# Differential self-attention in a decoder layer: the last block of keys is added to the partial sums of the softmax, one pair of maps by GpSimd and one by VectorE

**Profiler page.** How to read it: one execution, slowest core, us unless ns; L and a number is a source line. 1 busy time by engine, 2 the same in 40 slices (tenths; PEclk the granted TensorE clock), 3 DMA queues, 4 the chain that set the end, 5 groups by cost and what they waited for, 6 DMA issues and landing times.

```text
span 1469.5 us, 20034 instructions
## 1 busy us (share of the span) xinstructions
PE 1332.6 (91%) x6891; PEld 776.2 (53%) x6891; DVE 990.5 (67%) x1582; ACT 783.4 (53%) x1035; POOL 713.5 (49%) x365
## 2 busy tenths in 40 slices
PE   8999988888888888889989778999998999999996
PEld 6777433333333333337767554444443478888885
DVE  7666677877778777745675768888887285444343
ACT  4221466667666666665676365677765523232331
POOL 4333366676776766651121115655666966601011
PEclk9999799999999999999999898999999999999998
DMA  7463212323222221132563646778774337010100
GB/s 275 173 244 130 79 51 66 84 81 87 68 75 79 59 70 55 59 135 103 193 226 147 186 138 183 191 221 248 213 224 143 125 132 292 1 58 0 58 29 29
DMA packets 95277, 184.08 MB, mean 125 GB/s; under 512 B 15300, under 2 KB 17732, under 8 KB 94664
## 3 DMA queue, kind: packets, MB, share of 16 engines
q1 hardware_dynamic: 95176, 182.77, 39.4%
HBM read 113.24 MB, written 68.42 MB: 124 GB/s over the span
## 4 chain that ended last, share of the span: by engine, by line
PE 36%; issue 29%; DVE 13%; POOL 11%; ACT 7%; DMA 3%; SPq 0%; POOLq 0%; ACTq 0%; DVEq 0%
PE self_ps_o L1688 7%; PE self_ps_s L1640 6%; DVE self_neg_max L2098 6%; PE self_ps_t L91 5%; POOL cross_partial L841 4%; PE self_ps_s L91 4%; PE self_ps_t L1663 3%; PE self_ps_t L1673 2%; ACT self_probs L1856 2%; PE self_ps_t L1677 2%; PE self_ps_o L549 1%; PE self_ps_o L91 1%; POOL cross_out L848 1%; PE self_ps_t L1766 1%; POOL f_down_lo L899 1%
## 5 line engine op out<-in xcount | busy, mean ns | idle before, releaser
L2098 DVE TENSOR_REDUCE self_neg_max<-self_ps_s 128x1 f32<-128x512 f32 x512 | 322.9, 683 | 114.4 <-PE self_ps_s L1640 114.3
L1856 ACT ACTIVATE self_probs<-self_ps_t 128x1024 f32<-128x1024 f32 x256 | 248.5, 1022 | 110.0 <-PE self_ps_t L1663 107.2
L2000 POOL TENSOR_TENSOR self_partial<-self_probs 128x1024 f32<-128x1024 f32 x64 | 156.8, 2469 | 158.2 <-ACT self_probs L1856 158.2
L1640 PE MATMUL self_ps_s<-self_k_stack,self_q_stack 48*128 48x512 f32 x512 | 175.8, 445 | 37.1 <-DVE self_neg_max L2098 30.2
L929 DVE TENSOR_REDUCE cross_minima<-self_ps_s 128x32 f32<-128x512 f32 x256 | 162.5, 681 | 22.1 <-PE self_ps_s L520 16.6
L1688 PE MATMUL self_ps_o<-self_probs,self_v 128*32 128x512 f32 x1024 | 140.7, 622 | 24.3 <-DVE self_first L2128 12.6
L2000 POOL TENSOR_TENSOR self_partial<-self_partial,self_probs 128x1024 f32<-128x1024 f32 x64 | 157.4, 2480 | 3.3 <-ACT self_probs L1856 2.2
L703 ACT ACTIVATE cross_probs<-self_ps_t 128x1024 f32<-128x1024 f32 x128 | 125.6, 1021 | 50.9 <-PE self_ps_t L543 48.9
L1640 PEld LDWEIGHTS self_ps_s<-self_k_stack,self_q_stack 48*128 48x128 f32 x512 | 77.4, 193 | 123.4 <-DVE self_neg_max L2098 112.7
L91 PE MATMUL self_ps_t<-f_y_hi,f_up_hi 128*128 128x512 f32 x352 | 137.4, 390 | 0.5 <-DVE f_y_lo L995 0.5
L91 PE MATMUL self_ps_t<-f_y_lo,f_up_hi 128*128 128x512 f32 x352 | 137.0, 389 | 0.0
(11 more groups left out here) (287 smaller groups left out, 2665.3 us busy)
## 6 DMA issues: line engine op xcount, KB each, us to landing
self_q_stack<-scratch_q SPq DMA_DIRECT2D x192, 64.0 KB, 2.2
self_k_stack<-scratch_k SPq DMA_DIRECT2D x192, 64.0 KB, 2.2
cross_q_stack<-scratch_cq SPq DMA_DIRECT2D x48, 256.0 KB, 5.0
cross_k_stack<-scratch_ck SPq DMA_DIRECT2D x48, 256.0 KB, 6.9
scratch_q<-parts SPq DMA_DIRECT2D x8, 1024.0 KB, 4.0
scratch_k<-parts SPq DMA_DIRECT2D x8, 1024.0 KB, 4.0
scratch_ck<-m_parts SPq DMA_DIRECT2D x16, 512.0 KB, 2.8
scratch_cq<-m_parts SPq DMA_DIRECT2D x16, 512.0 KB, 2.8
```

The lines of the kernel that those rows point to most:

```text
L1640: pe.matmul(bank[:, :], q_stack[rows, h % SLOTS, pair, n * P:(n + 1) * P], k_stack[rows, h % SLOTS, pair, :], start=True, stop=True).then_ ...
L1856: act.activation(probs[:, st % PB, 2 * pair:2 * pair + 2, :], slot[:, :, :], ACT.Exp, scale=SCALE).then_inc(turn_read, 1)
L2000: pool.tensor_tensor(total, former if c == 1 else total, probs[:, st % PB, heads, :], ALU.add).then_inc(added, 1)
L2098: dve.tensor_reduce(neg_max[:, h % 2, col:col + 1], bank[:, :], AX_X, ALU.max, negate=True).then_inc(scores_read, 1)
```

**Timings so far.**

| | before |
|---|---|
| time, median of 3 runs | 1473.33 us (1470.82 to 1480.43) |
| time of the profiled execution | 1471.3 us |
| its span in the profile | 1469.5 us |
| TensorE busy | 1332.6 us, 91% |
| VectorE busy | 990.5 us, 67% |
| ScalarE busy | 783.4 us, 53% |
| GpSimd busy | 713.5 us, 49% |
| busy between 400 and 500 us: TensorE, VectorE, ScalarE, GpSimd | 86.21, 77.79, 65.73, 72.63 us |
| granted clock between 400 and 500 us | 0.98 |

**Reference program.**

```python
q1, q2 = (q[:, :, :, 0], q[:, :, :, 1])
k1, k2 = (k[:, :, :, 0], k[:, :, :, 1])
scale = HD ** (-0.5)
s1 = jnp.einsum('bthd,bshd->bhts', q1, k1) * scale
p1 = jax.nn.softmax(s1, axis=-1)
o1 = jnp.einsum('bhts,bshd->bthd', p1, v)
s2 = jnp.einsum('bthd,bshd->bhts', q2, k2) * scale
p2 = jax.nn.softmax(s2, axis=-1)
o2 = jnp.einsum('bhts,bshd->bthd', p2, v)
lam = lam1 - lam2 + LAMBDA_INIT
attn = o1 - lam * o2
rms = jax.lax.rsqrt(jnp.mean(attn * attn, axis=-1, keepdims=True) + EPS)
```

**Patch.** GpSimd adds a fifth time in each group: the fourth block of keys of the first two maps. VectorE adds the fourth block of the other two maps, after its reads of the first step of the next group. TensorE makes the sums from `self_partial` alone. The waits count the fifth add and a new semaphore for that of VectorE.

```diff
--- before.py
+++ after.py
@@ -1199,6 +1199,9 @@
         bias_in = [sem(f"bias_in{n}") for n in range(SLOTS)]
         scores_ready, scores_read, turned_hi = sem("scores_ready"), sem("scores_read"), sem("turned_hi")
         turn_ready, turn_read, added = sem("turn_ready"), sem("turn_read"), sem("added")
+        last_added = sem("last_added")
+
+        ADDS = 5
         products_done, inverse_done, output_read = sem("products_done"), sem("inverse_done"), sem("output_read")
         diff_done, squares_done, rms_done = sem("diff_done"), sem("squares_done"), sem("rms_done")
         out_done, out_stored = sem("out_done"), [sem(f"out_stored{n}") for n in range(2)]
@@ -1368,7 +1371,8 @@
                   (rotated_ready, NTURNS * B), (hi_done, NTURNS * B), (lo_done, NTURNS * B), (v_done, TT * B),
                   (parts_out[0], DMA * NTURNS * B // 2), (parts_out[1], DMA * NTURNS * B // 2),
                   (centred_w, len(CENTRED)), (centred_out, DMA * len(CENTRED)), (means_done, len(CENTRED)),
-                  (turned_hi, NH), (diff_done, NH // 2), (squares_done, NH // 2), (rms_done, NH // 2), (added, 4 * NH),
+                  (turned_hi, NH), (diff_done, NH // 2), (squares_done, NH // 2), (rms_done, NH // 2), (added, ADDS * NH),
+                  (last_added, NH),
                   (const_in, 2 * DMA), (consts_set, 1), (ones_set, 2), (w3_hi_done, len(PIECES3)),
                   (w3_lo_done, len(PIECES3)), (consts3_in, 4 * DMA)]
         spent += [(each, len(range(n, len(order), len(ring)))) for n, each in enumerate(ring_full)]
@@ -1666,16 +1670,13 @@
 
                 def sums(h):
                     bank = turn_free(("sums", h))[:, 0, :]
-                    exp_done(pe, TT * h + TT - 1, 1)
                     if h == 0:
                         pe.wait_ge(consts_set, 1)
-                    for u in range(4):
-                        pe.matmul(bank[HW * u:HW * (u + 1), :], ones[:, :], probs[:, (TT * h + TT - 1) % PB, u, :],
-                                  start=True, stop=False)
-                    pe.wait_ge(added, 4 * (h + 1))
+                    pe.wait_ge(added, ADDS * (h + 1))
+                    pe.wait_ge(last_added, h + 1)
                     for u in range(4):
                         mm = pe.matmul(bank[HW * u:HW * (u + 1), :], ones[:, :], partial[:, h % 2, u, :],
-                                       start=False, stop=True)
+                                       start=True, stop=True)
                     mm.then_inc(turn_ready, 1)
 
                 def product(h, c):
@@ -1850,8 +1851,9 @@
                             if st >= PB and pair == 0:
                                 h, c = divmod(st - PB, TT)
                                 act.wait_ge(products_done, pv_at["pv", h, c] + 1)
-                                if c < TT - 1:
-                                    act.wait_ge(added, 4 * h + (2 if c < 2 else 4))
+                                act.wait_ge(added, ADDS * h + (2, 2, 4, 5)[c])
+                                if c == TT - 1:
+                                    act.wait_ge(last_added, h + 1)
                             slot = ready(("exp", st, pair))
                             act.activation(probs[:, st % PB, 2 * pair:2 * pair + 2, :], slot[:, :, :], ACT.Exp,
                                            scale=SCALE).then_inc(turn_read, 1)
@@ -1986,16 +1988,17 @@
                     pool.tensor_tensor(rotated[:, n % 2, S:2 * S], products[:, n % 2, 2, :],
                                        products[:, n % 2, 3, :], ALU.add).then_inc(rotated_ready, 1)
                 for h in range(NH):
-                    for c in (1, 2):
-                        for pair in range(2):
+                    for c in (1, 2, 3):
+
+                        for pair in range(2 if c < 3 else 1):
                             st = TT * h + c
                             heads = slice(2 * pair, 2 * pair + 2)
                             total = partial[:, h % 2, heads, :]
                             exp_done(pool, st, pair)
                             if c == 1 and h >= 2:
                                 pool.wait_ge(turn_ready, turn_at["sums", h - 2] + 1)
-                            if c == 2:
-                                pool.wait_ge(added, 4 * h + pair + 1)
+                            if c > 1:
+                                pool.wait_ge(added, ADDS * h + 2 * (c - 2) + pair + 1)
                             former = probs[:, (st - 1) % PB, heads, :]
                             pool.tensor_tensor(total, former if c == 1 else total, probs[:, st % PB, heads, :],
                                                ALU.add).then_inc(added, 1)
@@ -2119,6 +2122,13 @@
                         dve.wait_ge(head_out[i % RING], DMA * (i // RING))
                     dve.tensor_copy(head_parts[:, i % RING, 0, :].bitcast(F32R), centred[:, i % DEPTH, :]
                                     ).then_inc(head_hi, 1)
+
+                def add_last(h):
+                    exp_done(dve, TT * h + TT - 1, 1)
+                    dve.wait_ge(added, ADDS * h + 4)
+                    total = partial[:, h % 2, 2:4, :]
+                    dve.tensor_tensor(total, total, probs[:, (TT * h + TT - 1) % PB, 2:4, :], ALU.add
+                                      ).then_inc(last_added, 1)
 
                 def normalise(h):
                     dve.wait_ge(inverse_done, h + 1)
@@ -2177,6 +2187,8 @@
                         normalise(normalised[st])
                     for key in uses[st][2:]:
                         read(key)
+                    if TT <= st <= STEPS and st % TT == 0:
+                        add_last(st // TT - 1)
                     if st in normalised and normalised[st] % 2:
                         combine(normalised[st] // 2)
                     if st in finished:
```

**Effect.** New time over old: 1.037, so slower.

The changed kernel took 1539.64 us, the median of four runs (1521.73 to 1548.31), beside 1474.03 us for the kernel before: the ratio is 1.037, with a 95% interval of 1.0332 to 1.0407. A second set of four runs gave 1545.93 us beside 1474.54 us, a ratio of 1.0461 (1.0406 to 1.0516). The first ratio is that of its two fast runs, 1521.73 and 1532.77 us; the other two, over 1.5% above the fastest, count as slow runs. By the medians the kernel is 66 to 71 us slower, about 4%, and the runs of its first set spread over 27 us where those of the kernel before spread over 10.

A forecast was written before the change was run, and what follows sets the result against it. The prediction took TensorE's ordered queue to set the self-attention's pace; VectorE's add of 1.5 to 1.9 us less the 0.99 us pass, say 0.6 us in 32 groups, gave 1473 + 19 = 1492 us, 8 times in 10 within 1477 to 1507.

The forecast's parts named there:

- TensorE is held behind the scores by VectorE's add, and VectorE's idle time comes too late to help: Self-attention: VectorE's add delays the bank-freeing read, moving scores and sums back by its length; 2.27 us idle comes only afterwards.
- The add takes 1.37 us alone and 1.5 to 1.9 us beside GpSimd's add: VectorE's 128x1024 add: about 1.37 us like a same-size subtraction, estimated 1.5 to 1.9 us because GpSimd's adds overlap it.
- A group grows by 0.6 us, 32 groups by 19 us: Self-attention path: add less removed pass lengthens each group 0.5 to 0.9 us, say 0.6, about 19 us over 32 groups.
- The rule, the add less the 0.99 us of the pass: Self-attention group: growth is VectorE's add, estimated 1.5 to 1.9 us, minus TensorE's removed 0.99 us pass.
- GpSimd's further add costs the path nothing: GpSimd in each self-attention group: the extra add fills idle time, 4.91 us ahead of its next group, costing nothing.
- The pass taken out is worth 0.99 us of each group: TensorE's sums: removing the first of two passes takes 0.99 us from each of 32 groups, about 32 us in all.
- the case that most of the pass is saved, priced at 1454 us: Add fits TensorE's wait for the exponential, saving about 0.6 us per group: 1454 us; faster by over 1% had chance 0.04.

**Why the prediction was right in direction and wrong in size.**

The prediction said 1492 us, 1477 to 1507, slower because VectorE's new add holds up TensorE by more than the pass that is gone. The kernel took 1540 to 1546 us.

**The main cause is TensorE's clock, and it was not in the sum.** Between 200 and 600 us the granted clock was 0.99 before and 0.81 in the changed kernel, that is, TensorE ran at 1.2 GHz instead of 2.4 GHz for about (1 - 0.81) x 2 x 400 = 150 us of these 400. The change does two things to TensorE in a group: it takes 1 us of products away, and it makes TensorE stand idle for 1.37 us in one piece behind VectorE's add. These runs tell the parts from each other:

| kernel | time, and the kernel before beside it | clock, 200 to 600 us, in one profiled execution |
|---|---|---|
| before | 1474.5 us | 0.99 |
| changed | 1545.9 us (1474.5) | 0.81 |
| changed, VectorE's add and its wait left out | 1485.8 us (1474.5) | 0.93 |
| changed, GpSimd's add of the fourth block left out | 1534.0 us (1470.6) | 0.86 |
| changed, both adds of the fourth block left out | 1495.3 us (1470.6) | 0.91 |
| changed, a pass of useless products right before the sums | 1551.9 us (1474.5) | 0.90 |
| changed, the same pass inside TensorE's wait | 1492.6 us (1474.5) | 0.96 |

The last row shows it best. With 30 passes of useless products put into the wait, and nothing else touched, the kernel was 53 us faster, and the same passes behind the wait, where the idle time of 1.37 us stays, made it no faster. At full clock two groups took 31.01 us in the changed kernel and 31.05 us with the passes in the wait: the path is the same, so of the 71 us of loss 53 are the clock's. The remaining 18 us are the longer path, below, and what the clock still lacks at 0.96.

The wait is shown as a cause by the last two rows, which have nearly the same work: the mean clocks of their runs were 0.928 to 0.944 with the wait empty and 0.957 to 0.965 with the wait filled. The missing pass has its part where the wait stays: with the pass put back right before the sums two groups at full clock took 32.76 us instead of 31.01, some 28 us more in all, but the kernel took only 6 us more, so some 22 us came back through the clock, by this estimate. What the missing pass does by itself is less clear. With it gone and no add on VectorE the clock was 0.93, and 0.91 with GpSimd's add gone too, but in both TensorE also waited 1.0 us ahead of a product of scores in every second group, where it waited 0.32 us before. Whether fewer products would lower the clock without that wait, no run shows.

The Trainium skill, "TensorE: Matmul & The Clock Gate", section "What's actually happening", says that the gate of the clock follows how busy TensorE has been of late and knows two levels, and its section "A second HAM failure mode: psum-queue depth-cycling" tells of a kernel in which small pieces of idle time between groups of products make the clock swing. The trace agrees with the two levels and the swinging: the same eight products with v took 1.04 us at one level and 1.93 us at the other, and the clock fell again and again in a stage in which TensorE's idle time came in pieces of 0.79 and 1.37 us.

Point by point:

- *TensorE is held behind the scores by VectorE's add, and VectorE's idle time comes too late to help.* Right. The add runs between two reads of scores, TensorE's wait ahead of the following product of scores grew from 0.24 to 1.37 us, and VectorE's later idle time did not make it up, since at full clock two groups were 0.54 to 0.58 us longer.
- *The add takes 1.37 us alone and 1.5 to 1.9 us beside GpSimd's add.* Wrong. It took 1.22 us in nearly all groups, although GpSimd's add began 0.8 us after it and so overlapped the last 0.4 us. Only the adds of the last two groups, which lay wholly in GpSimd's work, took 3.38 and 3.28 us; with GpSimd's fifth add left out all 32 took 1.21 to 1.22 us.
- *A group grows by 0.6 us, 32 groups by 19 us.* The rule, the add less the 0.99 us of the pass, was right and gives 1.22 - 0.99 = 0.23 us. At full clock two groups took 31.01 to 31.05 us where they took 30.47, that is 0.27 to 0.29 us for each and about 9 us for 32. In the last group TensorE waited 6.07 us for VectorE's add ahead of the sums, where it had waited 0.57 us for GpSimd's. Together the path explains some 14 us of the 71, by this estimate.
- *GpSimd's further add costs the path nothing.* Right but for the last group: without it the ratio to the kernel before was 1.0397, between 1.037 and 1.0461 of the changed kernel with it. In the last group VectorE's add took 1.22 us without it and 3.28 us with it, and TensorE's wait ahead of the sums was 3.98 us instead of 6.07.
- *The pass taken out is worth 0.99 us of each group.* In the path of the changed kernel it was, within about 0.06 us. With the pass removed and no add at all it was worth half, 16 us in 32 groups, for the difference of two maps on VectorE took 1.60 instead of 0.87 us; and by the clock that kernel was 25 us slower than before. So the case that most of the pass is saved, priced at 1454 us, would not have come true even with an add that cost nothing.

The step that failed is the silent one: all durations were read at a clock of 0.98 to 1.00 and taken to stay so. Nothing in the sum asked what the clock would do with less work and more waiting on TensorE; it fell to 0.81 in the self-attention, and some 53 of the 71 us come from that. The direction was forecast for a reason that holds, a path that grows, but that reason alone gives some 14 us, about 1%.

What stays open: how much of the clock each of the two parts costs when both act, since the low stretches come at other places in each run (the changed kernel's own runs lie 1521.73 to 1552.02 us); and whether missing products lower it without a longer wait. VectorE's difference of two maps grew to 1.60 us where it started 1.3 us into GpSimd's add, which then ran on for 1.05 us; where it started 2.0 us into it, with 0.3 us to run, it took 0.86 to 0.87 us, in the kernel before and in three groups of that same run. That the two are tied is shown by these durations; no run moved GpSimd's add alone. A place for the add that makes no engine wait was not tried.

**What to carry to other kernels.**

Before work is moved off TensorE, or a wait is put into its queue, in a stage where it is busy 86% of the time in short bursts, ask what the clock will do: read the granted clock of that stage, and allow for a loss of some per cent if its idle time grows. Here a pass of 1 us less and a wait of 1.4 us more in each 15 us cost far more through the clock (53 us) than through the path (some 14 us), and useless products placed in the wait won those 53 us back. And place an addition on another engine by where it stands in that engine's queue: what counts is which read, which frees which bank, comes behind it.

**What the runs showed of the hardware.**

- Taking work off TensorE can cost time: with a pass of 1 us in 15 us removed and nothing added, the granted clock from 200 to 600 us went from 0.99 to 0.91 and the kernel from 1470.6 to 1495.3 us. A wait of 1.01 us in every second group, up from 0.32 us, came with it.
- Where products lie matters as well as how many there are: the same useless pass gave 1492.6 us inside the wait and 1551.9 us right behind it. The longer path accounts for about 30 x 0.99 = 30 us of these 59, an estimate; the clock, 0.96 and 0.90 from 200 to 600 us, for the others.
- VectorE's add of two 128x1024 tiles took 1.22 us where it started ahead of GpSimd's add and 3.28 to 3.38 us wholly inside GpSimd's adds; with GpSimd's fifth add left out the last one took 1.22 us as well. The Trainium skill, "GPSIMD Engine Reference", section "1. Specifications", says that GpSimd shares its interfaces to SBUF with VectorE and that VectorE's instructions with two inputs from SBUF contend with it; the two durations agree with that.

The two slow adds, with GpSimd's work beside the first of them, and TensorE's wait ahead of the last sums:

```profile
712.25 2.82 POOL L2003 TENSOR_TENSOR self_partial<-self_partial,self_probs 128x1024 f32<-128x1024 f32 x1
712.76 3.38 DVE L2130 TENSOR_TENSOR self_partial<-self_partial,self_probs 128x1024 f32<-128x1024 f32 x1
...
725.94 3.28 DVE L2130 TENSOR_TENSOR self_partial<-self_partial,self_probs 128x1024 f32<-128x1024 f32 x1 [6.37 <-POOL self_partial L2003]
729.37 1.94 PE L1678 MATMUL self_ps_t<-self_partial,self_ones 128*32 128x512 f32 x8 [6.07 <-DVE self_partial L2130]
```

The last sums of the kernel before, and the last add of VectorE and the last sums with GpSimd's fifth add left out:

```profile
652.53 1.07 PE L1677 MATMUL self_ps_t<-self_partial,self_ones 128*32 128x512 f32 x8 [0.57 <-POOL self_partial L2000]
```

```profile
715.19 1.22 DVE L2130 TENSOR_TENSOR self_partial<-self_partial,self_probs 128x1024 f32<-128x1024 f32 x1 [6.35 <-POOL self_partial L2003]
716.56 1.94 PE L1678 MATMUL self_ps_t<-self_partial,self_ones 128*32 128x512 f32 x8 [3.98 <-DVE self_partial L2130]
```
